# A routed and shared expert layer on one core: the last 64 columns of the shared expert in three packed passes, and the work around them in another order

## Chip, cores and metric

The program runs on one core of a Trainium2 chip. The metric is the device time of one execution in microseconds (us), lower is better; the time before is 655.39 us, the median of three runs.

## What is computed

Images are cut into patches and embedded, text rows are joined to them (16 sequences of 325 rows of 192), one linear attention layer follows, and then a feed-forward layer in which each row goes through 6 of 128 routed experts and, all of them, through one shared expert. Only the feed-forward layer matters here; its two products are

```python
gu = jnp.einsum('ech,ehf->ecf', xb, W_gate_up)
g, u = jnp.split(gu, 2, axis=-1)
inter = jax.nn.silu(g) * u
yb = jnp.einsum('eci,eih->ech', inter, W_down)
...
shared = jax.nn.silu(x @ Wsg) * (x @ Wsu) @ Wsd
return (routed + shared).reshape(B, S, H)
```

The shared expert is 928 wide: seven parts of 128 columns and a last one of 32, whose 32 gate and 32 up columns stand side by side as the "last 64 columns".

## The kernel before

Every factor is split into a high and a low part of a shorter float type (fp32r), and a product is made as hi x hi, hi x lo and lo x hi, summed in PSUM. The 192 inputs of a row are held as three moving operands: the first 128 as all_hiA and all_loA, and the other 64 as all_B, with the high parts on partitions 0 to 63 and the low parts on 64 to 127. A part of the shared expert's first product so takes five passes over the rows of a chunk: hiA with s_hi and s_lo, loA with s_hi, B with s_hi and s_lo (s_up, lines 1340 to 1356).

The 5200 rows go through the shared expert in 14 chunks. Chunk 0 (208 rows), 1 and 2 (384 rows each) are done "ahead", while the last image is still being normalized and the list of active experts is made; ten more go along with ten pairs of routed experts (together, one iteration of a loop for each pair), and the last one goes alone at the end (s_alone, with END), where its rows are added to what the experts have left in the result, loaded once all adds are done, by a product with the identity (s_add). Twenty of the 128 experts are active in this input.

Per chunk o and part m: TensorE makes the gate and up products (s_up); ScalarE takes silu of the gate into s_gate (s_silu, line 962); VectorE multiplies by up into s_inter (s_mul, 1850); ScalarE copies that into the high part s_in_hi (s_hi_part, 971) and VectorE subtracts for the low part s_in_lo (s_lo_part, 1862). For the last part both halves and a second copy of the high one go into the 96 rows of s_last. Then s_down (1358) multiplies 128 rows (a tile; three of them in a chunk, two in chunk 0) by s_dn for parts 0 to 6 and by s_dl for s_last, and the sum of the two halves of the bank goes out by ScalarE (s_half, 983) and VectorE (s_sum, 1870) into s_rows. A tile that takes over the bank of an earlier one waits for that one's s_sum. Two buffers each of s_gate and s_inter are used in turn, by m % 2.

Each engine runs its own instructions in the order in which they are written, and waits at semaphores; all order here is written by hand. GpSimd's queue gathers an expert's rows by the token list that VectorE has made (slots, slot_tokens; the tile slot_tok), scatter-adds the experts' results, and adds the chunks' s_rows into the result; SyncE's queue loads weights as soon as the list of active experts (rank, pick, order) is there.

Of the kernel before, what the change touches and what calls it, by code (L numbers as in the profile page):

```python
# [63 lines left out]
END = 3  # L64
PACKED_BANKS = (0, 6, 5, 2, 7, 0, 1, 2)
# [47 lines left out]
def build(nc, xp, txt, wtok, wgu, wdn, wsg, wsu, wsd, w_first, c_base, c_late,  # L113
# [5 lines left out]
    with ExitStack() as ctx:  # L119
# [17 lines left out]
        s_lo = keep("s_lo", [128, 2, 2 * IS], F32R)  # L137
        s_dn = keep("s_dn", [128, FM, 2 * D], F32R)
# [120 lines left out]
        s_inter = [sb(f"s_inter{i}", [128, WIDTH]) for i in range(2)]  # L259
        s_last = sb("s_last", [3 * LAST, WIDTH], F32R)  # L260
# [134 lines left out]
        s_lo_set = sem("s_lo_set")  # L395
        sd_hi_set = sem("sd_hi_set")
# [60 lines left out]

        s_end_ready = sem("s_end_ready")
        added_in = sem("added_in")
        stored = sem("stored")  # L460
        sg_mm = sem("sg_mm")
        su_mm = sem("su_mm")
# [39 lines left out]
        with nc.Block() as block:  # L502
# [294 lines left out]
            def _(act):  # L797
# [164 lines left out]
                def s_silu(o, width, m, alone=False):  # L962
                    act.wait_ge(sg_mm, SM * o + m + 1)
                    if alone == PACKED and m < FM:
# [3 lines left out]
                    act.activation(s_gate[m % 2][0:r, 0:width], up_banks(m, alone)[0][0:r, 0:width],  # L968
                                   ACT.Silu).then_inc(s_gate_ready, 1)

# [22 lines left out]
                def s_alone(o, so_far, width, tiles, stores):  # L993
                    s_silu(o, width, 0, True)
                    for m in range(1, SM):
                        s_silu(o, width, m, True)
                        s_hi_part(o, width, m - 1)
                    s_hi_part(o, width, SM - 1)
# [16 lines left out]
                s_silu(0, width, 1, PACKED)  # L1015
                normed(n2, h1, last)
# [14 lines left out]
                s_hi_part(0, width, 5)  # L1031
                s_silu(0, width, 7, PACKED)
                s_hi_part(0, width, 6)
# [12 lines left out]
                for m in range(3, SM):  # L1046
                    s_silu(1, width, m, ALONE)
                    s_hi_part(1, width, m - 1)
                s_hi_part(1, width, SM - 1)
# [17 lines left out]
                for m in range(2, SM):  # L1067
                    s_silu(2, width, m, ALONE)
                    s_hi_part(2, width, m - 1)
                s_hi_part(2, width, SM - 1)  # L1070
# [5 lines left out]
                def together(j):  # L1076
# [48 lines left out]
            def _(pe):  # L1125
# [214 lines left out]
                def s_up(o, data, width, m, alone=False, free=None):  # L1340
# [5 lines left out]
                    if m < FM:  # L1346
                        products = ((m * 128, 128, gate_bank, sg_mm), (UP + m * 128, 128, up_bank, su_mm))
                    else:
                        products = ((m * 128, 2 * LAST, gate_bank, sg_mm),)
# [42 lines left out]
                def s_alone(o, at, width, tiles, rows_out, loads):  # L1392
# [775 lines left out]
```

## Time and profile before

| what | value |
|---|---|
| time, median of three runs | 655.39 us (654.05 to 657.38) |
| profiled execution, its time | 654.27 us |
| profiled execution, its span | 652.4 us |
| granted TensorE clock, mean | 0.997 of the upper level |
| TensorE products, busy | 639.1 us (98%) |
| VectorE, busy | 505.6 us (77%) |
| ScalarE, busy | 377.5 us (58%) |
| GpSimd, busy | 223.6 us (34%) |

The span runs from the first to the last instruction of the profiled execution. Products are pipelined: a product's own time (0.34 us for 384 columns) is longer than the time to the next one, so that "busy" on TensorE says that the pipeline was filled, and what a product costs is the distance of two starts. An idle time in a row is that of the engine just before the instruction, and the name behind the arrow is what ended it.

### The profile page before, as it was taken

To read this page: it belongs to the slowest core of one execution; us is meant where nothing else is said; L and a number is where in the kernel's file an instruction comes from. 1 tells how busy PE (TensorE), PEld (TensorE's weight loads), DVE (VectorE), ACT (ScalarE), POOL (GpSimd) and SP (SyncE) were. 2 spreads that over 40 slices of the span, in tenths; PEclk is the share of its full clock that TensorE was granted. 3 is DMA by queue.
4 is the path that set the end of the run, shared out by engine and by line. 5 is a ranking of instruction groups with operands and counts; after the bars stand their busy time and mean duration, and the time that the engine had idled before them with its cause. 6 is when DMAs were issued, how large, how long until landed. Compare 5 with 4: busy or idle time off the path is not lost.

```text
span 652.4 us, 17464 instructions
## 1 busy us (share of the span) xinstructions
PE 639.1 (98%) x4877; PEld 618.1 (95%) x4878; DVE 505.6 (77%) x1553; ACT 377.5 (58%) x893; POOL 223.6 (34%) x326
## 2 busy tenths in 40 slices
PE   7999999999999999999999999999999999999997
PEld 7999999999999888889999999999999999999997
DVE  2568888888888888767878787878787878787863
ACT  1467676767766676535555555646464646464643
POOL 3233323333243210220343434343434343434340
PEclk9999999999999999999999999999999999999999
DMA  8356444555543333613454454545363635454452
GB/s 238 119 175 191 150 151 146 150 163 167 160 137 120 98 109 80 145 41 79 105 121 108 108 120 94 132 94 128 81 130 78 142 79 130 98 113 115 107 121 54
DMA packets 75044, 79.54 MB, mean 122 GB/s; under 512 B 6489, under 2 KB 66793, under 8 KB 75018
## 3 DMA queue, kind: packets, MB, share of 16 engines
q1 hardware_dynamic: 61498, 64.55, 33.4%
q0 software_dynamic: 11760, 12.31, 12.6%
q10 hardware_dynamic: 1760, 2.39, 1.2%
q8 instruction: 10, 0.16, 0.1%
q14 instruction: 16, 0.13, 0.1%
HBM read 51.91 MB, written 19.32 MB: 109 GB/s over the span
## 4 chain that ended last, share of the span: by engine, by line
PE 87%; DVE 5%; DMA 3%; issue 2%; ACT 1%; POOL 1%; ACTq 0%; DVEq 0%; POOLq 0%; SPq 0%
PE bank L1355 24%; PE bank L1320 12%; PE bank L1372 7%; PE bank L1131 6%; PE bank L1152 5%; PE bank L1212 4%; PE bank L1201 4%; PE bank L1373 3%; PE bank L1182 3%; PE bank L1334 2%; PE bank L1335 2%; PE bank L1336 2%; PE bank L1167 1%; PE bank L1170 1%; DMA base<-c_base 1%
## 5 line engine op out<-in xcount | busy, mean ns | idle before, releaser
L1859 DVE TENSOR_TENSOR s_inter<-s_gate,bank 128x384 f32<-128x384 f32 (+1 forms) x112 | 60.2, 539 | 43.4 <-PE bank L1355 35.0
L1372 PE MATMUL bank<-s_dn,s_in_hi 128*128 128x384 f32 (+1 forms) x287 | 87.6, 367 | 1.0 <-DVE s_in_lo L1867 1.0
L968 ACT ACTIVATE s_gate<-bank 128x384 f32<-128x384 f32 (+1 forms) x112 | 53.3, 477 | 58.1 <-PE bank L1355 58.1
L764 POOL DMA_INDIRECT result<-y_rows,put_idx x40 | 66.5, 1662 | 54.9 <-DVE y_rows L1846 39.3
L1355 PE MATMUL bank<-all_hiA,s_hi 128*128 (+4 forms) x210 | 73.8, 351 | 1.4 <-DVE s_inter L1859 1.3
L1373 PE MATMUL bank<-s_dn,s_in_lo 128*128 128x192 f32 (+1 forms) x287 | 72.1, 251 | 0.0
L1355 PE MATMUL bank<-all_B,s_hi 128*128 (+4 forms) x210 | 70.2, 334 | 0.0
L1355 PE MATMUL bank<-all_B,s_lo 128*128 (+4 forms) x210 | 70.2, 334 | 0.0
L1355 PE MATMUL bank<-all_loA,s_hi 128*128 (+4 forms) x210 | 70.0, 333 | 0.0
L1355 PE MATMUL bank<-all_hiA,s_lo 128*128 (+4 forms) x210 | 69.8, 332 | 0.0
L960 ACT ACTIVATE gate<-bank 116x192 f32<-116x192 f32 x80 | 26.5, 331 | 66.7 <-PE bank L1320 66.4
L1372 PEld LDWEIGHTS bank<-s_dn,s_in_hi 128*128 128x128 f32 (+1 forms) x287 | 53.8, 187 | 2.2 <-DVE s_in_lo L1867 1.8
L1373 PEld LDWEIGHTS bank<-s_dn,s_in_lo 128*128 128x128 f32 (+1 forms) x287 | 54.5, 190 | 0.0
L754 POOL DMA_INDIRECT x_rows<-yw_rows,get_idx x46 | 44.1, 959 | 27.3 <-POOL get_idx L750 20.3
L1867 DVE TENSOR_TENSOR s_in_lo<-s_inter,s_in_hi 128x384 fp32r<-128x384 f32 (+1 forms) x98 | 52.6, 537 | 0.7 <-ACT s_in_hi L976 0.6
L836 ACT ACTIVATE y<-h,shift,rstd 128x192 f32<-128x192 f32 (+4 forms) x96 | 45.5, 538 | 11.4 <-POOL shift L684 11.2
L976 ACT ACTIVATE s_in_hi<-s_inter 128x384 fp32r<-128x384 f32 (+1 forms) x98 | 49.5, 505 | 2.9 <-DVE s_inter L1859 2.9
L1822 DVE TENSOR_TENSOR gu_lo<-raw_gu,gu_hi 128x928 fp32r<-128x928 f32 x42 | 46.9, 1117 | 1.0 <-ACT gu_hi L942 1.0
L1334 PE MATMUL bank<-down_hi,inter_hi 116*96 116x192 f32 x160 | 42.5, 266 | 0.0
L1320 PE MATMUL bank<-x_st,gu_lo 128*116 128x192 f32 x160 | 42.4, 265 | 0.0
L1320 PE MATMUL bank<-x_loA,gu_hi 128*116 128x192 f32 x160 | 42.4, 265 | 0.0
L1320 PE MATMUL bank<-x_hiA,gu_lo 128*116 128x192 f32 x160 | 42.3, 264 | 0.0
(242 smaller groups left out, 2116.7 us busy)
## 6 DMA issues: line engine op xcount, KB each, us to landing
raw_gu<-wgu SPq DMA_DIRECT2D x22, 464.0 KB, 3.7
raw_gu<-wgu SPq DMA_DIRECT2D x44, 232.0 KB, 4.9
patches<-xp SPq DMA_DIRECT2D x14, 588.0 KB, 4.4
down_w<-wdn SPq DMA_DIRECT2D x22, 348.0 KB
result<-s_rows POOLq DMA_DIRECT2D x12, 288.0 KB, 7.0
result<-h SPq DMA_DIRECT2D x16, 192.0 KB
yw_rows<-y SPq DMA_DIRECT2D x16, 192.0 KB
all_hiA<-y_hiA SPq DMA_DIRECT2D x16, 162.5 KB, 2.6
```

The source lines that it names most:

```text
L764: pool.indirect_dma_start(acc[:, :], bass.IndirectOffsetOnAxis(ap=put_idx[:, h:h + 1], axis=0), y_rows[:, h, :], None, compute_op=ALU.add) ...
L836: ins = act.activation(c["y"][0:r, t, 0:cols], h[0:r, t, 0:cols], ACT.Identity, bias=c["shift"][0:r, t:t + 1], scale=c["rstd"][0:r, t:t + 1])
L968: act.activation(s_gate[m % 2][0:r, 0:width], up_banks(m, alone)[0][0:r, 0:width], ACT.Silu).then_inc(s_gate_ready, 1)
L976: act.activation(s_in_hi[:, m, 0:width], s_inter[m % 2][:, 0:width], ACT.Copy).then_inc(s_hi_ready, 1)
L1320: mm = pe.matmul(ps, w, x[:, :], start=i == 0, stop=i == 4)
L1334: pe.matmul(ps, inter_hi[:, m, rows], w_hi[:, m, :], start=m == 0, stop=False)
L1355: mm = pe.matmul(ps[0:r, 0:width], w, x, start=i == 0, stop=i == 4)
L1372: pe.matmul(bank[0:r, 0:2 * D], s_in_hi[:, m, rows], s_dn[:, m, :], start=m == 0, stop=False)
L1373: pe.matmul(bank[0:r, 0:D], s_in_lo[:, m, rows], s_dn[:, m, 0:D], start=False, stop=False)
L1822: dve.tensor_tensor(gu_lo[n % 2][:, h, :], raw_gu[n % 2][:, h, :], gu_hi[n % 2][:, h, :].bitcast(F32), ALU.subtract).then_inc(gu_split, 1)
L1859: dve.tensor_tensor(s_inter[m % 2][0:r, 0:width], s_gate[m % 2][0:r, 0:width], up, ALU.mult).then_inc(s_inter_ready, 1)
L1867: dve.tensor_tensor(lo_part, s_inter[m % 2][0:r, 0:width], hi_part.bitcast(F32), ALU.subtract).then_inc(s_lo_ready, 1)
```

## The change

The five passes of the last 64 columns become three. A new weight tile s_we holds, side by side, the high and the low parts of those columns (64 and 64), so that hiA and B each meet both in one pass of 128 columns; loA needs the high ones only. The products with the high columns are then in rows 0 to 63 of the bank, those with the low ones in rows 64 to 127, and they have to be added: ScalarE copies the upper rows (s_ends_part) into the free upper half of s_inter's second buffer (s_ends), VectorE adds the lower ones (s_ends_sum), and silu and product go on from there. The product of s_last with s_dl in tile 0 is moved into tile 1's work (after four of its seven parts in the loop and in chunks 1 and 2, after six in the last chunk; in chunk 0 behind the transposes for the expert list). The orders of ScalarE and VectorE are rewritten around it; in the loop the expert's gated rows and the split of x now go ahead of tile 0's sum.

```diff
+        s_we = keep("s_we", [128, 2, 4 * LAST], F32R)
...
+        s_ends = s_inter[FM % 2][2 * LAST:4 * LAST, :]
...
@@ ScalarE
+                def s_ends_part(o, width, alone=False):
+                    act.wait_ge(s_ends_mm, o + 1)
+                    act.wait_ge(s_lo_ready, SM * o + FM - 1)
+                    act.activation(s_ends[:, 0:width], up_banks(FM, alone)[0][2 * LAST:4 * LAST, 0:width],
+                                   ACT.Copy).then_inc(s_ends_half, 1)
...
+                act.wait_ge(s_lo_set, 2 * PIECES)
+                act.activation(s_we[:, :, 0:2 * LAST], s_hi[:, :, FM * 128:FM * 128 + 2 * LAST], ACT.Copy)
+                act.activation(s_we[:, :, 2 * LAST:4 * LAST], s_lo[:, :, FM * 128:FM * 128 + 2 * LAST],
+                               ACT.Copy).then_inc(s_we_set, 1)
                 normed(n2, h1, last)
...
                     silu(j, 1, 2)
-                    s_silu(o, WIDTH, 7)
+                    s_ends_part(o, WIDTH)
                     inter_part(j, 1, 0)
                     s_hi_part(o, WIDTH, 6)
+                    s_silu(o, WIDTH, 7)
+                    silu(j, 1, 3)
                     s_hi_part(o, WIDTH, 7)
-                    silu(j, 1, 3)
+                    inter_part(j, 1, 1)
+                    split_x(j, 2)
                     s_half(o, PER_PAIR * j + ADDED_AHEAD, WIDTH, TILES, 0)
-                    split_x(j, 2)
-                    inter_part(j, 1, 1)
                     gu_part(j, 2, 1)
                     down_part(j, 2)
                     s_half(o, 0, WIDTH, TILES, 1)
@@ TensorE, s_up
+                    if m == FM:
+                        pe.wait_ge(s_we_set, 1)
+                        pe.matmul(gate_bank[:, 0:width], s_we[:, 0, :], data[0], start=True, stop=False)
+                        pe.matmul(gate_bank[0:2 * LAST, 0:width], s_we[:, 0, 0:2 * LAST], data[1], start=False, stop=False)
+                        pe.matmul(gate_bank[:, 0:width], s_we[:, 1, :], data[2], start=False, stop=True).then_inc(s_ends_mm, 1)
+                        return
...
+                def s_down_all(o, width, tiles, alone):
+                    s_down(o, width, tiles, 0, alone, range(FM - 1))
+                    s_down(o, width, tiles, 1, alone, range(END_AT))
+                    s_down(o, width, tiles, 0, alone, range(FM - 1, SM))
+                    s_down(o, width, tiles, 1, alone, range(END_AT, SM))
+                    s_down(o, width, tiles, 2, alone)
...
@@ TensorE, s_alone
-                    for t in range(tiles):
-                        s_down(o, width, tiles, t, END, bank_free=(y_ready, rows_out) if t == 1 else None)
-                        if t > 0:
-                            s_add(t - 1, loads)
-                    s_add(tiles - 1, loads)
+                    s_down(o, width, tiles, 0, END, range(FM - 1))
+                    s_down(o, width, tiles, 1, END, range(FM - 1), bank_free=(y_ready, rows_out))
+                    s_down(o, width, tiles, 0, END, range(FM - 1, SM))
+                    s_down(o, width, tiles, 1, END, range(FM - 1, SM))
+                    s_add(0, loads)
+                    s_down(o, width, tiles, 2, END)
+                    s_add(1, loads)
+                    s_add(2, loads)
...
@@ TensorE, together
-                    s_down(o, WIDTH, TILES, 0)
+                    s_down(o, WIDTH, TILES, 0, parts=range(FM))
                     turn_rows(j, 2)
                     count_rows(j, 4, 0)
-                    s_down(o, WIDTH, TILES, 1)
+                    s_down(o, WIDTH, TILES, 1, parts=range(END_AT))
+                    s_down(o, WIDTH, TILES, 0, parts=range(FM, SM))
+                    s_down(o, WIDTH, TILES, 1, parts=range(END_AT, SM))
                     down(j, 1, 0)
@@ VectorE
+                def s_ends_sum(o, width, alone=False):
+                    dve.wait_ge(s_ends_half, o + 1)
+                    dve.tensor_tensor(s_ends[:, 0:width], up_banks(FM, alone)[0][0:2 * LAST, 0:width], s_ends[:, 0:width],
+                                      ALU.add).then_inc(s_ends_ready, 1)
...
                     gated(j, 1, 2)
-                    s_mul(o, WIDTH, 7)
+                    s_ends_sum(o, WIDTH)
                     inter_low(j, 1, 0)
                     s_lo_part(o, WIDTH, 6)
+                    s_mul(o, WIDTH, 7)
+                    gated(j, 1, 3)
                     s_lo_part(o, WIDTH, 7)
-                    gated(j, 1, 3)
+                    inter_low(j, 1, 1)
+                    split_x(j, 2)
                     s_sum(o, WIDTH, TILES, 0)
-                    split_x(j, 2)
-                    inter_low(j, 1, 1)
```

END_AT is 4, LAST 32, FM 7 and SM 8. Three places show what moved; "bank" is a PSUM bank, numbers behind a name tell buffers apart.

TensorE in the pair loop, around the last 64 columns of a chunk (all_hiA, all_loA, all_B are the moving operands), before and now:

```order
L1320 MATMUL bank0<-x_st_131,gu_lo1_139 116x192
L104 REGISTER_ALU
L1355 MATMUL bank5<-all_hiA,s_hi 64x384
L1355 MATMUL bank5<-all_hiA,s_lo 64x384
L1355 MATMUL bank5<-all_loA,s_hi 64x384
L1355 MATMUL bank5<-all_B,s_hi 64x384
L1355 MATMUL bank5<-all_B,s_lo 64x384
L1312 REGISTER_ALU
L1320 MATMUL bank1<-x_hiA_129,gu_hi1_134 116x192
```

```order
L1354 MATMUL bank0<-x_st_131,gu_lo1_139 116x192
L105 REGISTER_ALU
L1383 MATMUL bank5<-all_hiA,s_we 128x384
L1384 MATMUL bank5<-all_loA,s_we 64x384
L1385 MATMUL bank5<-all_B,s_we 128x384
L1346 REGISTER_ALU
L1354 MATMUL bank1<-x_hiA_129,gu_hi1_134 116x192
```

Two passes are gone; in the first and the third the stationary side is now 128 columns wide.

ScalarE in chunk 0, from the copy of part 5 to the weights of the last image but one (s_gate is silu's result, countT the image's counts, w_rows the weights of the routed rows; the 128x384 rows belong to chunk 1), before and now:

```order
L976 ACTIVATE s_in_hi_115<-s_inter1_120 128x208
L968 ACTIVATE s_gate1_118<-bank2 32x208
L976 ACTIVATE s_in_hi_115<-s_inter0_119 128x208
L968 ACTIVATE s_gate0_117<-bank5 128x384
L873 ACTIVATE countT<-bank4,room_89 128x326
L875 ACTIVATE room_89<-bank4,room_89 128x1
L978 ACTIVATE s_last_121<-s_inter1_120 32x208
L980 ACTIVATE s_last_121<-s_inter1_120 32x208
L968 ACTIVATE s_gate1_118<-bank0 128x384
L864 ACTIVATE w_rows_83<-w_raw_81,w_inv_93 128x128 x2
L864 ACTIVATE w_rows_83<-w_raw_81,w_inv_93 69x128
L991 ACTIVATE s_rows_122<-bank7 104x192
```

```order
L995 ACTIVATE s_in_hi_115<-s_inter1_120 128x208
L987 ACTIVATE s_inter1_120<-bank2 64x208
L995 ACTIVATE s_in_hi_115<-s_inter0_119 128x208
L980 ACTIVATE s_gate1_118<-s_inter1_120 32x208
L980 ACTIVATE s_gate0_117<-bank5 128x384
L880 ACTIVATE countT<-bank4,room_89 128x326
L882 ACTIVATE room_89<-bank4,room_89 128x1
L997 ACTIVATE s_last_121<-s_inter1_120 32x208
L999 ACTIVATE s_last_121<-s_inter1_120 32x208
L980 ACTIVATE s_gate1_118<-bank0 128x384
L871 ACTIVATE w_rows_83<-w_raw_81,w_inv_93 128x128 x2
L871 ACTIVATE w_rows_83<-w_raw_81,w_inv_93 69x128
```

The copy of the upper 64 rows comes new behind part 5's, silu of the last 32 rows goes behind part 6's copy, and all behind it stands after both.

VectorE at the end of chunk 1 (le and slot_tok are the slot counts and the token list of the first expert, gu_lo the low part of its weights, s_rows tile 0's sum), before and now:

```order
L1792 TENSOR_SCALAR le_153,before_154<-bank4,rest 96x325
L476 TENSOR_LOAD order_150
L476 ISA x2
L1799 ISA
L1799 TENSOR_TENSOR tok_155<-before_154,tok_base_132 96x2
L1802 SCALAR_TENSOR_TENSOR past_156<-tok_155,slot_no_157 96x2
L1805 TENSOR_TENSOR slot_tok_158<-tok_155,past_156 96x2
L1859 TENSOR_TENSOR s_inter1_120<-s_gate1_118,bank0 32x384
L1867 TENSOR_TENSOR s_in_lo_116<-s_inter0_119,s_in_hi_115 128x384
L1867 TENSOR_TENSOR s_last_121<-s_inter1_120,s_last_121 32x384
L1822 TENSOR_TENSOR gu_lo0_138<-raw_gu0_125,gu_hi0_133 128x928
L1874 TENSOR_TENSOR s_rows_122<-bank7,s_rows_122 128x192
```

```order
L1902 TENSOR_TENSOR s_inter1_120<-bank0,s_inter1_120 64x384
L1914 TENSOR_TENSOR s_inter1_120<-s_gate1_118,s_inter1_120 32x384
L1922 TENSOR_TENSOR s_last_121<-s_inter1_120,s_last_121 32x384
L1841 TENSOR_SCALAR le_153,before_154<-bank4,rest 96x325
L483 TENSOR_LOAD order_150
L483 ISA x2
L1848 ISA
L1848 TENSOR_TENSOR tok_155<-before_154,tok_base_132 96x2
L1851 SCALAR_TENSOR_TENSOR past_156<-tok_155,slot_no_157 96x2
L1854 TENSOR_TENSOR slot_tok_158<-tok_155,past_156 96x2
L1871 TENSOR_TENSOR gu_lo0_138<-raw_gu0_125,gu_hi0_133 128x928
L1929 TENSOR_TENSOR s_rows_122<-bank7,s_rows_122 128x192
```

The count of slots and the token list, which stood ahead of the last part's product, now stand behind it and its subtraction.

## Rows read from the trace of the kernel before

**Rows 1.** Windows: stretch: length, busy us (instructions) of each engine, granted clock, DMA share, GB/s.

```profile
218.00:293.00 75.00, 69.95 (x476) 64.61 (x474) 56.66 (x196) 42.79 (x106) 13.64 (x19) 1.00 0.35 94
...
427.40:460.90 33.50, 33.50 (x262) 33.08 (x262) 26.63 (x66) 18.84 (x42) 13.99 (x14) 1.00 0.49 111
...
628.30:652.40 24.10, 20.37 (x122) 19.32 (x120) 9.51 (x20) 8.85 (x20) 6.31 (x6) 1.00 0.33 68
```

**Rows 2.** Chain that ended last, pair loop: start us, us, what.

```profile
430.38 1.82 PE bank L1355 x10
463.88 1.82 PE bank L1355 x10
```

**Rows 3.** Timeline, one pair iteration: start us, us, engine, line, instruction [idle before, releaser].

```profile
448.88 0.35 PE L1355 MATMUL bank<-all_hiA,s_hi 128*64 x1
...
449.08 0.13 PEld L1355 LDWEIGHTS bank<-all_loA,s_hi 128*64 128x64 f32 x1
...
449.78 0.25 PE L1320 MATMUL bank<-x_hiA,gu_hi 128*116 128x192 f32 x1
...
449.98 0.48 ACT L968 ACTIVATE s_gate<-bank 32x384 f32<-32x384 f32 x1 [0.56 <-PE bank L1355]
...
452.79 0.27 PE L1379 MATMUL bank<-s_dl,s_last 96*128 96x192 f32 x1
...
453.26 0.45 PE L1372 MATMUL bank<-s_dn,s_in_hi 128*128 128x384 f32 x1
...
455.47 0.29 PE L1334 MATMUL bank<-down_hi,inter_hi 116*96 116x192 f32 x1
...
456.23 0.36 DVE L1874 TENSOR_TENSOR s_rows<-bank,s_rows 128x192 f32<-128x192 f32 x1 [0.44 <-ACT s_rows L991]
```

**Rows 4.** Weight loads by form: times run, busy us, mean ns, idle before.

```profile
L1355 PEld LDWEIGHTS bank<-all_hiA,s_lo 128*128 128x128 f32 x196 | 37.2, 190 | 0.0
```

**Rows 5.** Timeline, ScalarE ahead of the last image's normalization.

```profile
234.11 1.43 ACT L836 ACTIVATE y<-h,shift,rstd 128x192 f32<-128x192 f32 x3 [0.84 <-POOL shift L684]
```

**Rows 6.** Timeline, chunk 0 of the shared expert and the list of active experts.

```profile
245.49 0.37 DVE L1867 TENSOR_TENSOR s_in_lo<-s_inter,s_in_hi 128x208 fp32r<-128x208 f32 x1
...
245.72 0.42 PE L1355 MATMUL bank<-all_hiA,s_hi 128*128 128x384 f32 x1 [0.61 <-DVE s_inter L1859]
...
245.89 0.47 ACT L968 ACTIVATE s_gate<-bank 128x384 f32<-128x384 f32 x1
...
248.88 0.33 ACT L991 ACTIVATE s_rows<-bank 104x192 f32<-104x192 f32 x1
...
250.53 0.28 DVE L1941 TENSOR_SCALAR pick<-iota,place 128x128 f32<-128x128 f32 x1
...
251.44 0.38 PE L1447 MATMUL bank<-pick,ecol 128*1 128x128 f32 x2
```

**Rows 7.** Timeline, the end of chunk 1.

```profile
261.79 0.55 DVE L1867 TENSOR_TENSOR s_in_lo<-s_inter,s_in_hi 128x384 fp32r<-128x384 f32 x1
...
262.25 0.55 DVE L1792 TENSOR_SCALAR_CACHE_REDUCE le<-bank,rest 96x325 bf16<-96x325 f32 x1
...
267.46 0.36 DVE L1874 TENSOR_TENSOR s_rows<-bank,s_rows 128x192 f32<-128x192 f32 x1
...
267.87 0.44 PE L1372 MATMUL bank<-s_dn,s_in_hi 128*128 128x384 f32 x1
```

**Rows 8.** Timeline, the end of chunk 2.

```profile
289.43 0.36 DVE L1874 TENSOR_TENSOR s_rows<-bank,s_rows 128x192 f32<-128x192 f32 x1 [0.61 <-ACT s_rows L991]
...
290.38 0.36 PE L1372 MATMUL bank<-s_dn,s_in_hi 128*128 128x384 f32 x1
```

**Rows 9.** Timeline, the last pair iteration and the chunk behind it.

```profile
626.31 0.16 DVE L1805 TENSOR_TENSOR slot_tok<-tok,past 96x2 f32 x1
...
645.81 0.59 PE L1386 MATMUL bank<-added_rows,ident 128*128 128x192 f32 x2 [0.29 <-DMA added_rows<-result]
```

**Rows 10.** Chain that ended last, its end.

```profile
642.83 2.94 DMA added_rows<-result
```

More of the change, by code:

```diff
@@ L64 @@
 END = 3
+END_AT = 4
 PACKED_BANKS = (0, 6, 5, 2, 7, 0, 1, 2)
@@ L994, in s_alone @@
                     s_silu(o, width, 0, True)
-                    for m in range(1, SM):
+                    for m in range(1, FM):
                         s_silu(o, width, m, True)
                         s_hi_part(o, width, m - 1)
-                    s_hi_part(o, width, SM - 1)
+                    s_hi_part(o, width, FM - 1)
+                    s_ends_part(o, width, True)
+                    s_silu(o, width, FM, True)
+                    s_hi_part(o, width, FM)
                     for t in range(tiles):
@@ L1045, in _ @@
                 weights(last)
-                for m in range(3, SM):
+                for m in range(3, FM):
                     s_silu(1, width, m, ALONE)
                     s_hi_part(1, width, m - 1)
-                s_hi_part(1, width, SM - 1)
+                s_hi_part(1, width, FM - 1)
+                s_ends_part(1, width, ALONE)
+                s_silu(1, width, FM, ALONE)
+                s_hi_part(1, width, FM)
                 act.wait_ge(h1_out, 32 * B)
@@ L1066, in _ @@
                 pairs = load_pairs(act, act_n)
-                for m in range(2, SM):
+                for m in range(2, FM):
                     s_silu(2, width, m, ALONE)
                     s_hi_part(2, width, m - 1)
-                s_hi_part(2, width, SM - 1)
+                s_hi_part(2, width, FM - 1)
+                s_ends_part(2, width, ALONE)
+                s_silu(2, width, FM, ALONE)
+                s_hi_part(2, width, FM)
                 first_k = load_first(act, act_n)
@@ L1354, in s_up @@
                         for i, (x, w) in enumerate(passes):
-                            mm = pe.matmul(ps[0:r, 0:width], w, x, start=i == 0, stop=i == 4)
+                            mm = pe.matmul(ps[:, 0:width], w, x, start=i == 0, stop=i == 4)
                         mm.then_inc(done, 1)
@@ L1433, in _ @@
                 s_up(1, data_1, AHEAD[1][1], 1, ALONE, 7)
-                s_down(0, width, tiles, 0, PACKED, range(4, SM))
+                s_down(0, width, tiles, 0, PACKED, range(4, FM))
                 pe.wait_ge(set_dve, 1)
@@ L1443, in _ @@
                 mm.then_inc(full_turned, 1)
+                s_down(0, width, tiles, 0, PACKED, range(FM, SM))
                 s_down(0, width, tiles, 1, PACKED)
@@ L1453, in _ @@
                 s_up(1, data_1, width, 7, ALONE)
-                for t in range(tiles):
-                    s_down(1, width, tiles, t, ALONE)
+                s_down_all(1, width, tiles, ALONE)
                 at, width, tiles = AHEAD[2]
@@ L1474, in _ @@
                 s_up(2, data, width, 7, ALONE)
-                for t in range(tiles):
-                    s_down(2, width, tiles, t, ALONE)
+                s_down_all(2, width, tiles, ALONE)
                 pe.wait_ge(big_out, 48 * B)
@@ L1878, in s_alone @@
                     s_mul(o, width, 0, True)
-                    for m in range(1, SM):
+                    for m in range(1, FM):
                         s_mul(o, width, m, True)
                         s_lo_part(o, width, m - 1)
-                    s_lo_part(o, width, SM - 1)
+                    s_lo_part(o, width, FM - 1)
+                    s_ends_sum(o, width, True)
+                    s_mul(o, width, FM, True)
+                    s_lo_part(o, width, FM)
                     for t in range(tiles):
```

46 lines of the change are left out of this document (29 added, 17 removed).

## The prediction

> **What bounds the kernel now.** I read the table of windows first. In one iteration of the pair loop (the stretch from 427.4 us) TensorE is busy 33.50 of 33.50 us, VectorE 26.63 and ScalarE 18.84, and the granted clock is 1.00, the upper of its two levels [rows 1]. The ten iterations are alike: the same ten passes begin 33.50 us apart [rows 2]. There every TensorE instruction taken out shortens the kernel, as long as the others keep up. Two stretches are not so: from 218 to 293 us (the last image and the three chunks of the shared expert done ahead) TensorE is busy 69.95 of 75.00 us, and in the last 24.10 us 20.37 [rows 1]. There the timeline and the chain of waits must say which engine ends each wait.
>
> The profiled execution has a span of 652.4 us and a time of 654.27 us; the median of the three runs, 655.39 us, is 1.12 us above that. The sum is made against the span.
>
> **Two passes fewer.** In the loop the five passes of the last 64 columns start at 448.88 and the next product at 449.78 us: 0.18 us each [rows 3]. Ten passes with 128 columns took 1.82 us with their tail, again 0.18 each [rows 2]: the width of the stationary side does not show in the spacing. Three passes in place of five save 2 x 0.175 = **0.35 us** in each chunk of 384 rows. The next weight load of 64 columns began with the pass before it and took 0.13 us, less than the 0.18 of the pass [rows 3]; with 128 columns a load takes 0.19 [rows 4], and such passes still come every 0.18.
>
> The Trainium skill, page "TensorE: Matmul & The Clock Gate", section "Part 2: What happens when you issue a matmul", says that the spacing in a stream of load and product pairs is set by both, and that a load's time grows with its columns. By the loads alone the edit would save 5 x 0.13 - (2 x 0.19 + 0.13) = 0.14 us a chunk. The rows above speak for the 0.35, since both widths run at the same spacing; the 0.14 is a rival below.
>
> **The longer chain, in the loop.** What was silu, product, copy, subtraction becomes copy of the upper 64 rows (ScalarE), sum (VectorE), silu, product, copy, subtraction. I give 0.48 us to a ScalarE step [rows 3] and 0.55 to a VectorE step [rows 7], and let each wait for what stands ahead of it in its engine's order. The third pass ends at 449.6; copy to 450.1; sum to 450.7; silu behind two other copies, 450.85 to 451.3; product behind two subtractions, 451.55 to 452.1; copy to 452.65; second copy and subtraction to 453.2. The product of s_last stood at 452.79 and the second tile began at 453.26 [rows 3]. Now the second tile begins 0.35 for the passes and 0.11 for the product itself earlier, at 452.80, and four of its seven parts lie ahead of s_last's product. From 453.26 to 455.47 are seven parts and that one product: 0.30 a part. So the product is due at 452.80 + 1.20 = 454.0, 0.8 us after its data. Cover holds; without it each iteration would pay the difference. The gated rows of the expert (moved ahead of the first tile's sum, with the split of x) are ready by some 454.3, and the product that reads them is due at 455.47 - 0.35 = 455.1. One more step on each engine, 0.48 and 0.55, fits into idle time of 14.7 and 6.9 us per iteration [rows 1]. Loop: **-0.35 us** per iteration.
>
> The later work of the iteration moves the other way. ScalarE reaches the half of the second tile some 0.3 us later than before in the iteration's own time, since the split, the gated rows and the first half now stand behind the longer chain; VectorE waits for it (sum at 456.23, idle 0.44 before it [rows 3]), and behind that stand the weights' low parts and the token list of the pair's last expert. For the next iteration there is slack. For the last one there is not, see the end.
>
> **The copies into s_we.** Two ScalarE steps of 128 columns, at most 0.5 us together, ahead of the last image's normalization; ScalarE sat idle 0.84 us there, waiting for GpSimd [rows 5]. Cost 0; without that cover 0.5.
>
> **Chunk 0.** Here TensorE was waiting already: 0.61 us for a product of VectorE [rows 6], which the change leaves where it was. So its two narrower passes bring nothing. But ScalarE runs without slack. Its silu of chunk 1 stood at 245.89. Now the new copy needs the subtraction that ends at 245.86, takes 0.34, the sum 0.36, and the silu of the last rows begins at 246.69: the silu of chunk 1 comes at 246.93, **1.04 us** later, and with it the counts, the weights and the half of tile 0 (248.88 before). VectorE's ranking of the experts stands behind that tile's sum. It made pick at 250.53 to 250.81, and now would at 251.85. TensorE needed pick at 251.44 without a wait; its own order lets it come at about 251.6, as s_last's product now stands behind the transposes. It waits until 251.93: **+0.49 us**.
>
> **Chunk 1.** VectorE used to do the token list before the last product, and TensorE waited for it. Now the product goes first. From the subtraction that ends at 262.34 the new chain is 0.48 + 0.55 + 0.48 + 0.55 + 0.48 + 0.55 and six hand-overs of 0.04 (as from 645.77 to 645.81 below): it ends near 265.7. Behind it stand the count of slots and the token list (1.34 us from 262.25 on [rows 7]), the low part of a weight half (1.12) and only then the sum of the first tile, which ended at 267.82 [rows 7]. New: 265.65 + 1.34 + 1.12 + 0.36 = 268.5. The third tile takes over the first tile's bank and waits for that sum: from 267.87 to 268.53, **+0.66 us**. What TensorE no longer waits earlier it waits here.
>
> **Chunk 2.** The same: the chain ends about 0.75 us later, and the sum of tile 0 moves from 289.43 to 290.18. Tile 2 went on at 290.38 without a wait [rows 8]; now it waits until 290.60: **+0.22 us**.
>
> **The end.** The last rows are loaded when all scatter-adds are done; that load landed at 642.83 + 2.94 = 645.77 us [rows 10], TensorE had waited 0.29 us for it, and went on at 645.81 [rows 9]. What goes ahead of it is GpSimd's chain of gathers and adds, which begins with the token list of the last pair at 626.31 [rows 9]. So the end follows VectorE's token list of iteration ten, and that iteration's 0.35, like those of the last chunk, become a longer wait for the load.
>
> Sum: +0.49 + 0.66 + 0.22 (ahead) - 9 x 0.35 (loop) + 0.3 (token list) = **-1.5 us**: span 650.9, the profiled execution 652.8, the median **653.9 us**. Measurements of this kernel tell a change from none at about 0.5%, 3.3 us.
>
> **Rivals.**
> 1. The ahead stage hides the longer chain. For it: I place steps to 0.1 us, and several engines wait there. Against: ScalarE and VectorE stand nearly gapless in the part I followed. With 0 in place of the 1.37, -2.85: 652.5 us. If there its passes pay too (another 0.7) and the wait of 0.61 in [rows 6] goes, -4.2: 651.2 us.
> 2. Loads set the spacing: 0.14 a chunk. +1.37 - 9 x 0.14 + 0.3 = +0.4: 655.8 us. Against it, the equal spacing in rows 2 and 3. The same holds if the change doesn't do what it says, with packed passes that take longer.
> 3. Slower: s_last's product stalls in every iteration. Its chain changes engine six times; a VectorE step that comes late by one low part of a weight half (1.1 us) would do it. It decides when the chain is 0.8 us later than I have it, and costs more than the passes save from 1.15 us on. At 1.7 us later each iteration is 0.55 longer: 1.4 + 10 x 0.55 = +7: 662 us. Against it: VectorE idles 6.9 us per iteration, and nothing that long stands ahead of these steps.
>
> **Chances.** Forecast 0.58, rival 1 0.26, rival 2 0.07, rival 3 0.09. Faster by over 0.5% (below 652.1) is most of rival 1 and the lower edge of the forecast, 0.26; slower by over 0.5% is most of rival 3, 0.07; the rest, 0.67, is within. The range takes in rival 1 and the unknown hand-overs of the forecast: 650.9 to 656.2.
>
> **What would show it.** Right: iterations of 33.15 us; no wait of TensorE for s_last in the loop; in the ahead stage new waits ahead of the product that reads pick and, about 1.6 us, ahead of tile 2 of chunk 1; at the end a wait of about 1.7 us for the added rows. Wrong: iterations that stay at 33.5 or grow, or a loop that starts no later than before.

## The result, and the profile after

The changed kernel takes 658.0 us (median of 20 runs, 655.1 to 660.9) where the kernel before takes 655.5 (20 runs beside them): 1.0036 of it, with an interval of 1.0023 to 1.0050. It is slower by 2.5 us, where I had forecast 1.5 us less. The profiled execution after took 657.81 us with a span of 656.1, against 654.27 and 652.4 before, so the two spans, 3.7 us apart, can be compared stage by stage. Up to the product that waits 0.61 us in chunk 0 [rows 6] they agree: 245.72 before, 245.77 after.

| stretch | before, us | after, us | difference | forecast |
|---|---|---|---|---|
| from that product to the loop's mark (296.46, now 300.59) | 50.74 | 54.82 | +4.08 | +1.37 |
| nine iterations, mark to mark | 301.35 | 298.67 | -2.68 | -3.15 |
| last mark (597.81, now 599.26) to the product of the added rows | 48.00 | 48.66 | +0.66 | +0.3 |
| from there to the end of the span | 6.59 | 8.18 | +1.59 | 0 |

The mark is the same row in each iteration, ten passes of 1.82 us in the chain that ended last; with rows 2 it is the row that comes 33.50 us apart. The table leaves out the 0.05 us by which the first product stands later.

The chain of the kernel after, first, third and last mark (start us, us, what):

```profile
300.59 1.82 PE bank L1392 x10
...
366.92 1.82 PE bank L1392 x10
...
599.26 1.81 PE bank L1392 x10
```

An iteration is now 33.19 us long on average. The loop does what was forecast of it, nearly; what was lost lies around it.

TensorE at the end of chunk 1, timeline of the kernel after (to be held against rows 7, where tile 2 began at 267.87 without a wait):

```profile
266.83 0.33 PE L1416 MATMUL bank<-s_dl,s_last 96*128 96x192 f32 x1 [0.96 <-DVE s_last L1922]
...
267.86 0.27 PE L1416 MATMUL bank<-s_dl,s_last 96*128 96x192 f32 x1
269.45 0.44 PE L1409 MATMUL bank<-s_dn,s_in_hi 128*128 128x384 f32 x1 [1.31 <-DVE s_rows L1929]
...
270.74 0.58 PE L1409 MATMUL bank<-s_dn,s_in_hi 128*128 128x384 f32 x1
271.12 0.36 PE L1410 MATMUL bank<-s_dn,s_in_lo 128*128 128x192 f32 x1
271.28 0.57 PE L1409 MATMUL bank<-s_dn,s_in_hi 128*128 128x384 f32 x1
...
272.88 0.41 PE L1416 MATMUL bank<-s_dl,s_last 96*128 96x192 f32 x1
...
277.43 0.30 PE L1335 MATMUL bank<-ident,x_rows 96*128 96x96 f32 x1 [0.48 <-DMA x_rows<-yw_rows,get_idx]
```

Three things are to be seen. The wait for tile 0's sum is there (1.31 us; I had 1.6). Behind it a part of tile 2 (the two products of one of its seven parts) takes 0.54 us (270.74 to 271.28), against 0.29 ahead of the waits. And the first expert's gathered rows, which nobody had waited for, end a wait at 277.43.

Windows of the kernel after, same place (columns as in rows 1):

```profile
269.00:270.00 1.00, 0.55 (x3) 0.55 (x4) 1.00 (x3) 0.00 (x0) 0.17 (x1) 0.98 0.28 87
270.00:271.00 1.00, 1.00 (x5) 1.00 (x5) 0.43 (x1) 0.00 (x0) 0.83 (x1) 0.50 0.28 88
...
272.00:273.00 1.00, 1.00 (x6) 1.00 (x5) 0.00 (x0) 0.00 (x0) 0.62 (x1) 0.50 0.60 174
273.00:274.00 1.00, 1.00 (x7) 1.00 (x7) 0.00 (x0) 0.83 (x2) 0.00 (x0) 0.81 0.65 181
274.00:275.00 1.00, 1.00 (x7) 1.00 (x6) 0.95 (x2) 0.83 (x4) 0.00 (x0) 1.00 0.28 81
```

From 270 to 273.4 us the granted clock is 0.50, the lower of its two levels (1.2 GHz): TensorE had waited 0.96 and 1.31 us just ahead of it. In the kernel before the clock is 1.00 throughout this stretch [rows 1].

The chain of the kernel after, through the end of chunk 1:

```profile
263.90 0.56 DVE s_inter L1902
264.49 0.53 ACT s_gate L980
265.04 0.56 DVE s_inter L1914
265.62 0.53 ACT s_last L997
266.18 0.33 DVE s_last L1922
...
267.94 0.17 DVE slot_tok L1854
...
268.37 0.82 POOL get_idx L757
...
271.68 5.70 DMA x_rows<-yw_rows,get_idx
```

This is the path that ended last: the new chain of the last part step by step, behind it the token list (at 267.94; before, it was made at 263.43, 1.18 us behind the count of slots at 262.25 in rows 7), and behind that GpSimd's gather, whose second half lands 5.70 us after its issue, at 277.38.

The same three steps in the kernel before, timeline:

```profile
263.43 0.16 DVE L1805 TENSOR_TENSOR slot_tok<-tok,past 96x2 int32<-96x2 f32 x1
...
266.59 1.64 POOL L754 DMA_INDIRECT x_rows<-yw_rows,get_idx  x1 [0.30 <-issue]
...
273.62 0.25 PE L1301 MATMUL bank<-ident,x_rows 96*128 96x96 f32 x1
```

That gather landed 6.4 us after its issue, at 273.0, and TensorE came to its rows at 273.62: it had 0.6 us to spare, and the change made it 4.4 us later.

At the end the same pattern stands, on TensorE, timeline of the kernel after:

```profile
645.80 0.35 PE L1416 MATMUL bank<-s_dl,s_last 96*128 96x192 f32 x1 [0.51 <-DVE s_last L1922]
...
647.92 0.59 PE L1431 MATMUL bank<-added_rows,ident 128*128 128x192 f32 x2 [1.36 <-DMA added_rows<-result]
...
649.46 0.57 PE L1409 MATMUL bank<-s_dn,s_in_hi 128*128 128x384 f32 x1
649.84 0.36 PE L1410 MATMUL bank<-s_dn,s_in_lo 128*128 128x192 f32 x1
650.00 0.57 PE L1409 MATMUL bank<-s_dn,s_in_hi 128*128 128x384 f32 x1
...
651.81 1.06 PE L1431 MATMUL bank<-added_rows,ident 128*128 128x192 f32 x4
```

The wait for the added rows is 1.36 us (I had 1.7; before 0.29 [rows 9]). Tile 2, which is put behind it, runs at 0.54 us a part again, and from the first product of the added rows to the last four it takes 3.89 us; before it took 2.52 (645.81 to 648.33).

The clock is lost more often, not only in this profile. Each run lists its mean granted clock: of the 69 runs of the kernel before that stand beside the experiments 26 have 1.000 and 7 have 0.995 or less, with a mean of 0.9979; of the 20 runs of the kernel after none is above 0.997, 17 have 0.995 or less, and the mean is 0.9936. (A mean of 0.997 need not mean a loss in these stages: the profiled execution before has it, and its clock is low only from 14 to 17 us, where that of the execution after is low too, and from 652 us on, behind the last product.)

### The profile page after: what moved, and what is told of

Same layout as the page of the kernel before. It is cut to its first block, busy times and chain, and to the rows that moved or that the text cites. A ratio compares the mean times of both kernels' runs of the same rounds, so it can differ in the third digit from the quotient of the medians.

```text
span 656.1 us, 17553 instructions
## 1 busy us (share of the span) xinstructions
PE 638.5 (97%) x4849; PEld 618.7 (94%) x4850; DVE 512.2 (78%) x1567; ACT 389.3 (59%) x909; POOL 224.0 (34%) x326
## 4 chain that ended last, share of the span: by engine, by line
PE 81%; DVE 6%; issue 3%; DMA 3%; ACT 2%; POOL 1%; DVEq 1%; POOLq 0%; ACTq 0%; SPq 0%
PE bank L1392 21%; PE bank L1354 12%; PE bank L1165 6%; PE bank L1409 6%; PE bank L1186 5%; PE bank L1246 4%; PE bank L1235 4%; PE bank L1216 3%; PE bank L1410 3%; PE bank L1368 2%; PE bank L1369 2%; PE bank L1370 2%; PE bank L1201 1%; PE bank L1204 1%; PE bank L1181 1%
## 5 line engine op out<-in xcount | busy, mean ns | idle before, releaser
L1409 PE MATMUL bank<-s_dn,s_in_hi 128*128 128x384 f32 (+1 forms) x287 | 90.4, 373 | 2.1 <-DVE s_rows L1929 1.8
L1914 DVE TENSOR_TENSOR s_inter<-s_gate,bank 128x384 f32<-128x384 f32 (+1 forms) x98 | 52.8, 539 | 32.9 <-PE bank L1392 29.5
L771 POOL DMA_INDIRECT result<-y_rows,put_idx x40 | 59.9, 1496 | 54.4 <-DVE y_rows L1895 38.7
L980 ACT ACTIVATE s_gate<-bank 128x384 f32<-128x384 f32 (+1 forms) x98 | 46.8, 479 | 50.6 <-PE bank L1392 50.5
L1392 PE MATMUL bank<-all_hiA,s_hi 128*128 (+2 forms) x196 | 69.1, 352 | 0.6 <-DVE s_inter L1914 0.6
L1392 PE MATMUL bank<-all_B,s_hi 128*128 (+2 forms) x196 | 65.5, 334 | 0.0
L1392 PE MATMUL bank<-all_B,s_lo 128*128 (+2 forms) x196 | 65.4, 334 | 0.0
L1392 PE MATMUL bank<-all_loA,s_hi 128*128 (+2 forms) x196 | 65.3, 333 | 0.0
L1392 PE MATMUL bank<-all_hiA,s_lo 128*128 (+2 forms) x196 | 65.1, 332 | 0.0
L1354 PE MATMUL bank<-x_st,gu_hi 128*116 128x192 f32 x160 | 42.2, 264 | 0.0
```

The source lines that it names most:

```text
L771: pool.indirect_dma_start(acc[:, :], bass.IndirectOffsetOnAxis(ap=put_idx[:, h:h + 1], axis=0), y_rows[:, h, :], None, compute_op=ALU.add) ...
L980: act.activation(s_gate[m % 2][own, 0:width], gate_in[0:r, 0:width], ACT.Silu).then_inc(s_gate_ready, 1)
L1354: mm = pe.matmul(ps, w, x[:, :], start=i == 0, stop=i == 4)
L1392: mm = pe.matmul(ps[:, 0:width], w, x, start=i == 0, stop=i == 4)
L1409: pe.matmul(bank[0:r, 0:2 * D], s_in_hi[:, m, rows], s_dn[:, m, :], start=m == 0, stop=False)
L1914: dve.tensor_tensor(s_inter[m % 2][0:r, 0:width], s_gate[m % 2][own, 0:width], up, ALU.mult).then_inc(s_inter_ready, 1)
```

## Experiments

All are edits of the changed kernel. Times are medians; a ratio is to the kernel before, run on the same chip.

**Products in TensorE's waits, chunk 1.** Nothing of the result changes; twelve products more are made.

```diff
-                    s_down(o, width, tiles, 0, alone, range(FM - 1, SM))
+                    s_down(o, width, tiles, 0, alone, range(FM - 1, FM))
+                    if o == 1:
+                        fill(psum[2], 5)
+                    s_down(o, width, tiles, 0, alone, range(FM, SM))
                     s_down(o, width, tiles, 1, alone, range(END_AT, SM))
+                    if o == 1:
+                        fill(psum[2], 7)
                     s_down(o, width, tiles, 2, alone)
```

> The changed kernel, with twelve products that nobody reads, into a free bank, put where TensorE waits in chunk 1: five ahead of s_last's product, seven ahead of tile 2. They take time that is waited away, 0.18 us each. Theory G (the first expert's gather sets the end of this stage): the granted clock stays 1.00 through 268 to 276 us, tile 2's 15 products take 2.4 us in place of 3.4, but the x_rows products still start at about 277.4, since the token list is where it was; the wait for x_rows grows from 0.5 to about 2 us; time as the changed kernel, 658.0 within 0.5. Rival C (the fallen clock is what this stage lost): the x_rows products start 1.7 us earlier and the time is 656.3.

657.1 us, ratio 1.0025 (1.0000 to 1.0050): a median between what theory and rival had, so that it decides neither way. Timeline, TensorE (this execution runs 2.7 us later from its first microseconds on, so that 279.30 stands for 276.6):

```profile
272.14 0.44 PE L1409 MATMUL bank<-s_dn,s_in_hi 128*128 128x384 f32 x1
...
274.23 0.27 PE L1416 MATMUL bank<-s_dl,s_last 96*128 96x192 f32 x1
...
279.30 0.30 PE L1335 MATMUL bank<-ident,x_rows 96*128 96x96 f32 x1 [1.25 <-DMA x_rows<-yw_rows,get_idx]
```

The clock stays 1.00 in this chunk, tile 2 goes from 272.14 to 274.23 in 2.1 us (3.4 in the profile above, 269.45 to 272.88), and yet TensorE gains 0.8 us only: the wait for the gather grows from 0.48 to 1.25. The gather was the limit, as theory G has it; and since it landed 0.8 us sooner here (4.88 us after its issue, in place of 5.70), that is all of what was gained. But the slow clock lies hardly less deep: in three other executions with this order (the next experiment, the one with tile 2 first, and the one without the move) TensorE came to x_rows without any wait, 32.3, 31.0 and 32.3 us after the product in chunk 0 (31.7 in the profile above, 27.9 before), since the clock had stayed low for 3.4 to 6.8 us. Two limits lie on top of each other, and taking one away leaves the other.

**Products in TensorE's waits, last chunk.**

```diff
+                    fill(psum[4], 2)
                     s_down(o, width, tiles, 0, END, range(FM, SM))
                     s_down(o, width, tiles, 1, END, range(FM - 1, SM))
+                    fill(psum[4], 7)
                     s_add(0, loads)
```

> The changed kernel, with nine products that nobody reads put where TensorE waits in the last chunk: two ahead of s_last's product, seven ahead of the first product of the added rows. Theory (at the end the waits pull the clock down, and tile 2, behind them, pays): added_rows still lands at about 647.9, the granted clock stays 1.00, tile 2 and the last products take 2.9 us in place of 4.7, and the time is 656.4 (1.6 less than the changed kernel). Rival (the tail is slow for another reason, the clock column only a companion): 658.0, as before the fill.

657.0 us, ratio 1.0023 (0.9999 to 1.0047): 1 us less by the medians, which these intervals do not part from none. The trace does (timeline, TensorE):

```profile
649.08 0.59 PE L1435 MATMUL bank<-added_rows,ident 128*128 128x192 f32 x2
...
651.60 0.84 PE L1435 MATMUL bank<-added_rows,ident 128*128 128x192 f32 x4
```

2.52 us from the one to the other, as before the change, and 6.62 us to the end of the span (655.7) in place of 8.18. From the last s_last product to the added rows are 1.49 us (647.59 to 649.08), where the changed kernel had 1.64; only TensorE is not idle in them. That fits the theory, idle time that lowers the clock and a clock that makes the tail longer, but one execution does not prove it here. With waits of 0.51 and 1.36 us the clock fell in the changed kernel, with 0.50 and 1.22 in the experiment before, and with 0.51 and 1.38 in the next one it did not. Chunk 1 is the stronger evidence: of the profiled executions that kept both of its waits unfilled (0.63 to 0.97 and 1.31 us) all five lost the clock there, and the one with products in them did not.

The Trainium skill, page "TensorE: Matmul & The Clock Gate", section "Part 1: The HAM clock gate", says that the throttled clock is the default and that activity releases it. This trace agrees, with 0.29 us a part behind the filled waits (649.77 to 650.06) against 0.54 in the changed kernel; the full clock behind the unfilled waits of the next experiment shows that short waits need not bring the lower one.

**Order in chunk 1.**

```diff
                 s_ends_sum(1, width, ALONE)
+                slots(0, 0, 1)
                 s_mul(1, width, 7, ALONE)
+                slot_tokens(0, 0)
                 s_lo_part(1, width, 7)
-                slots(0, 0, 1)
-                slot_tokens(0, 0)
-                gu_low(0, 0, 0)
                 s_sum(1, width, tiles, 0, ALONE)
+                gu_low(0, 0, 0)
                 gu_low(0, 0, 1)
@@ ScalarE
-                gu_part(0, 0, 0)
                 s_half(1, 16, width, tiles, 0, ALONE)
+                gu_part(0, 0, 0)
                 gu_part(0, 0, 1)
```

> The changed kernel, with VectorE's and ScalarE's order at the end of chunk 1 rewritten: the slot count goes into VectorE's idle time behind the sum of the two halves, the token list behind the product (some 1.7 us earlier), and tile 0's half and sum go ahead of the splitting of the expert's weights. Theory G: tile 2 starts at about 268.0 in place of 269.45 and at the full clock, but the x_rows products follow the gather, 1.7 us earlier: time 656.3. Rival C (waits and clock of TensorE in this chunk are the loss): with both gone the x_rows products start 3.5 us earlier: 654.5. Rival that neither matters: 658.0.

655.5 us, ratio 1.0002 (0.9979 to 1.0025), again between the theory's 656.3 and rival C's 654.5. Timeline, TensorE:

```profile
267.18 0.36 PE L1416 MATMUL bank<-s_dl,s_last 96*128 96x192 f32 x1 [1.21 <-DVE s_last L1922]
...
268.35 0.45 PE L1409 MATMUL bank<-s_dn,s_in_hi 128*128 128x384 f32 x1
...
275.59 0.30 PE L1335 MATMUL bank<-ident,x_rows 96*128 96x96 f32 x1 [1.34 <-DMA x_rows<-yw_rows,get_idx]
```

Tile 2 starts without a wait and the clock stays 1.00, but the x_rows products come 1.8 us earlier, not 3.5, with the token list 1.6 earlier (266.39): they follow it, as G says. What the profiled execution gains beyond that has nothing to do with this edit: the clock did not fall at its end, though the wait for the added rows was 1.38 us.

**Tile 2 ahead of the added rows.**

```diff
-                    s_add(0, loads)
                     s_down(o, width, tiles, 2, END)
+                    s_add(0, loads)
                     s_add(1, loads)
```

> The changed kernel, with tile 2 of the last chunk put ahead of the first product of the added rows, so that TensorE works while that load is under way. Theory (the tail pays its wait and then its clock): the 15 products run from 646.4 to 648.7 at the full clock, the six products of the added rows follow at once, their halves and sums go one behind the other, and the span ends some 3 us earlier: 655.0. Rival (the tail's end is set by the three stores that follow, or by the halves and sums): about 657.

655.8 us, ratio 0.9996 (0.9977 to 1.0015). From the loop's first mark to the end of the span are 352.7 us in place of 355.5: 2.8 less, where I had said 3; by the medians it is 2.2, between theory and rival.

**The loop alone.** The three chunks ahead and the last one are made as before the change.

```diff
-                    if m == FM:
+                    if m == FM and alone:
...
+                            mm = pe.matmul(gate_bank[0:2 * LAST, 0:width], w, x, start=i == 0, stop=i == 4)
+                        mm.then_inc(s_ends_mm, 1)
+                        return
+                    if m == FM:
...
-                s_down_all(1, width, tiles, ALONE)
+                for t in range(tiles):
+                    s_down(1, width, tiles, t, ALONE)
```

> Packed passes and the new order only in the ten iterations of the loop; the three chunks ahead and the last one with five passes, silu straight from the bank, and the old order of all engines. If the change's two halves are as the traces say (the loop gains 0.33 us an iteration, the ahead stage and the tail lose), the loop begins where it did before (about 296.5), each iteration takes 33.15, the token list of the last iteration is 0.6 us late in its iteration, and the time is 655.5 - 3.0 + 0.6 = 653.1 (ratio 0.996). Rival (the gain in the loop is used up at the end, since the load of the added rows follows GpSimd's chain and TensorE then waits with a falling clock): 655.

653.9 us, ratio 0.9972 (0.9954 to 0.9991), between the 653.1 expected and the rival's 655. The change pays where the passes set the pace, and it was the other stages that turned it round. The loop begins at 296.95 (before 296.46), and the wait for the added rows is 1.06 us, with no fall of the clock in this execution.

**s_last's product not moved, in the loop.**

```diff
-                    s_down(o, WIDTH, TILES, 0, parts=range(FM))
+                    s_down(o, WIDTH, TILES, 0)
                     turn_rows(j, 2)
                     count_rows(j, 4, 0)
-                    s_down(o, WIDTH, TILES, 1, parts=range(END_AT))
-                    s_down(o, WIDTH, TILES, 0, parts=range(FM, SM))
-                    s_down(o, WIDTH, TILES, 1, parts=range(END_AT, SM))
+                    s_down(o, WIDTH, TILES, 1)
```

> The changed kernel, in the loop with s_last's product back at the end of tile 0, ahead of the turning of x and of tile 1. By my count of the chain (s_last ready 0.5 us ahead of its product in the changed kernel, at 423.24 against 423.79, and the product due 1.5 us earlier without the move) TensorE waits 0.9 to 1.0 us in every iteration: iterations of 34.1 us, time 667 to 668, more if the clock falls with the waits. Rival (the engines' orders take up the slack): iterations of 33.2, time 658.

666.8 us (two runs), ratio 1.0174 (1.0140 to 1.0209). TensorE's waits in this kernel (us in total, times, longest):

```profile
PE bank L1416 <- DVE s_last L1920: 12.0, 13, 1.0
```

Ten of these waits, 10.1 us, lie in the loop: a microsecond in each iteration. That is rival 3's mechanism, made to happen: the longer chain is hidden only because the product was moved.

**Two passes back.** Two passes of 64 columns are made ahead of the packed ones, and overwritten.

```diff
                         pe.wait_ge(s_we_set, 1)
+                        for half in range(2):
+                            pe.matmul(gate_bank[0:2 * LAST, 0:width], s_lo[:, half, FM * 128:FM * 128 + 2 * LAST], data[2 * half],
+                                      start=True, stop=True)
```

> The changed kernel, with two passes of 64 columns back ahead of the three packed ones (their sums are overwritten by the first packed pass), all else as changed. If a pass costs its spacing of 0.175 us whatever its width, the loop's iterations are 33.50 us again and the time is 658.0 + 10 x 0.35 = 661.5. Rival (the packed passes' wider weight loads set their spacing, so that two narrow passes hide in part behind them): 0.14 to 0.2 an iteration, 659.5 to 660.

659.9 us, ratio 1.0073 (1.0049 to 1.0098). Timeline, TensorE:

```profile
452.99 0.35 PE L1384 MATMUL bank<-all_hiA,s_lo 128*64 x1
453.18 0.34 PE L1384 MATMUL bank<-all_B,s_lo 128*64 x1
453.35 0.33 PE L1386 MATMUL bank<-all_hiA,s_we 128*128 x1
453.52 0.34 PE L1387 MATMUL bank<-all_loA,s_we 128*64 x1
453.70 0.34 PE L1388 MATMUL bank<-all_B,s_we 128*128 x1
```

Narrow or wide, a pass comes 0.17 to 0.19 us after the last one. Iterations are 33.49 us (marks at 300.73 and 602.17), 0.31 more than with three passes: neither the 0.35 nor the 0.14 to 0.2, but nearer to the first. The 0.05 lie in the first packed pass: in the changed kernel, where it comes behind narrower products, the second one follows it after 0.25 us (418.58, 418.83), here, behind a pass of 384 columns, after 0.17; before the change the second of the five passes followed after 0.20 (448.88, 449.08). The total, 1.9 us more by the medians and not 3.5, is less than the iterations ask for. In the two profiled executions it is 2.2 us: 2.8 more in nine iterations, and 0.8 less behind the added rows, since the clock did not fall there in this one.

**The order repaired.** Chunk 0's list of active experts and ranking ahead of the last part's chain, chunk 1's token list back at its old place with a part of chunk 2 to cover the chain, tile 0's sums ahead of the splits and lists, and at the end all parts ahead of the s_last products and added rows.

```diff
+                slots(0, 0, 1)
+                slot_tokens(0, 0)
                 s_lo_part(1, width, 6)
...
+                s_down_all(1, width, tiles, ALONE, lambda: s_up(2, data_2, AHEAD[2][1], 0, ALONE))
...
+                    s_down(o, width, tiles, 2, END, range(FM))
+                    for t in range(tiles):
+                        s_down(o, width, tiles, t, END, range(FM, SM))
+                    for t in range(tiles):
+                        s_add(t, loads)
```

> The changed kernel with the order repaired where it lost: in chunk 0 the counts, the list of active experts and the ranking ahead of the last part's chain; in chunk 1 the token list where it was before, tile 0's half and sum ahead of the weights' splits, and chunk 2's part 0 ahead of s_last's product on TensorE, so that the chain is covered; the turning of the first gathered rows one part later; in chunk 2 tile 0's sum ahead of the token list; at the end all tiles' parts ahead of the s_last products and of the added rows. Theory (all that was lost is order): the loop begins at about 295.5, 5 us earlier than in the changed kernel, nothing over 0.6 us is waited for between 245 and 296, the granted clock stays 1.00, the tail after the last part takes 2 to 3 us less; time 650 (ratio 0.992). Rival (the longer chain costs wherever it is put, the gather or the stores set the end anyway): 653 to 654.

653.5 us, ratio 0.9961 (0.9941 to 0.9982): this expectation missed. The time is the rival's; the next experiment shows that its reason, a chain that costs wherever it is put, is not. Timeline, TensorE:

```profile
275.40 0.42 PE L1393 MATMUL bank<-all_hiA,s_hi 128*128 128x384 f32 x1 [3.00 <-DVE s_inter L1919]
```

TensorE ran into the next cover. Chunk 2's first product of VectorE stands behind the splitting of the expert's down weights, and that stood still 2.89 us for their load, which landed at 272.4; in the kernel before nobody on TensorE had needed it. Again the clock fell behind the wait.

**The down weights later.**

```diff
                 gu_part(0, 0, 1)
-                down_part(0, 0)
...
                     s_hi_part(2, width, m - 1)
+                    if m == 4:
+                        down_part(0, 0)
```

with VectorE's down_low(0, 0) moved the same way.

> The kernel of the experiment before (order repaired), with the splitting of the first expert's down weights, for which ScalarE and VectorE stood still until 272.4 us and TensorE behind them 3.0 us, moved behind part 4 of chunk 2. Theory (the last wait of this stage hung on that load, and the clock fell behind it): no wait of TensorE over 0.7 us between 245 and 296, the granted clock 1.00 there, the loop begins 3 to 4 us earlier than in the experiment before, by its own start; time 650 (ratio 0.992). Rival (the gather of the first expert's rows is next, 1 to 2 us behind): 652.

650.6 us, ratio 0.9923 (0.9900 to 0.9945). From the product in chunk 0 to the loop's mark are 49.4 us, less than the 50.7 of the kernel before; the tail is 5.0 us from the added rows' first product (644.58) to the end (649.6). It beats both kernels, the one before by 5.1 us.

## Why the prediction was wrong, point by point

**Two passes fewer: right, a little too large.** 0.30 us an iteration where I had 0.35. From pass to pass the spacing does not follow the width of the weights, and only the first packed pass is 0.05 dearer than a narrow one; the rival that weight loads set it (0.14) fell. The Trainium skill, page "TensorE: Matmul & The Clock Gate", section "Part 2: What happens when you issue a matmul", has the spacing set by load and product together; the loads alone, as I weighed them in the prediction, would have given the 0.14, and the packed passes at 0.17 to 0.18 us decide against that here.

**The longer chain in the loop: right.** No wait in any iteration. s_last is ready 0.55 us ahead of its product (423.24 and 423.79), where I had 0.8; without the move each iteration waits 1.0.

**Chunk 0: right in kind, too small.** pick came 1.43 us later and not 1.04 (silu of the last rows, which I gave 0.24 us, held ScalarE for 0.40, from 246.78 to 247.18), and TensorE reached the product that reads it at 252.30, 0.86 later. It waited 0.62 us already for the list of active experts, which I had not put down, and 0.20 for pick itself.

**Chunk 1: the step that failed.** I wrote: "What TensorE no longer waits earlier it waits here", and gave it 0.66. It cost 2.95: 0.86 us late at the product that reads pick, TensorE was 3.81 late at the x_rows products (277.43, before 273.62). The term I had summed was about right, for tile 2 began 0.72 later than chunk 0 explains (269.45, before 267.87); 1.44 came in tile 2 itself and 0.79 between it and the gathered rows. Two things were left out.

The first: I put the token list behind the chain and asked only what it delays on VectorE, the sum of tile 0. But GpSimd's gather starts with that list. It came 4.5 us later, and with 5.7 us from issue to landing, its rows became the path. Shown by the third experiment (x_rows 1.8 us earlier with the list 1.6 earlier) and the first (a full clock, and a longer wait for the gather).

The second: a wait is not worth its own length only. Behind 0.96 and 1.31 us of waiting the clock fell to 0.50, and tile 2 took 3.4 us from its first to its last product, for 2.1 before and in the first experiment.

**Chunk 2:** waits of 0.37 and 0.45 us behind the chain, 0.41 us net from 3.72 late at its first packed pass to 4.13 at its last product; forecast 0.22.

**The end: the wait right, its price missed.** "Become a longer wait for the load" is what happened (1.36 us). I priced only the arrival of the load. Tile 2, behind it, ran at the lower clock: 1.59 us. The second experiment agrees, and the third shows that it need not happen every time. The token list of iteration ten was 0.57 us late and not 0.3.

So of 5.2 us between forecast and outcome, 2.7 lie ahead of the loop, 0.5 in the loop, 0.4 in the last token list and 1.6 in the tail. My third rival had the right sign for the wrong place: it lost time in the loop, where cover held. What stays open: how the 4.1 us ahead of the loop divide into gather and clock in an average run, since the two lie within a microsecond of each other and vary by as much.

## What to carry to other kernels

A chain made longer is paid for by all that is queued behind it: go through each engine's queue to the first transfer that starts there, and ask when its data are needed. Two waits close together on TensorE, such as the 0.96 and 1.31 us here, should be priced with the work right behind them at half speed as well; independent products put into them cost nothing (tile 2 began no later in the first experiment), and work put ahead of the wait gained 2.8 us at the end. After each repair look for the next cover that it uses up, as the down weights here.

## What the runs showed of the hardware

The same wait does not always cost the clock. With 1.31 us of waiting in chunk 1 the granted clock was 0.50 for 3.4 us in one execution and for 6.8 in another (second experiment); at the end waits of 1.36 us were followed by the lower clock in the changed kernel, and a wait of 1.38 us by none in the third experiment. What stood ahead of the wait seems to count: waits without such a neighbour (the loop alone and two passes back at the end, 1.06 and 1.28; chunk 1 of the first and third experiments, 1.25 for x_rows, 1.21 and 1.34) were followed by no fall in any of these five places, while two waits close behind each other, as the 0.96 and 1.31 us above or the 0.51 and 1.36 at the end, were followed by one in seven of eight. No experiment varied this alone.

Half a gather (96 rows) landed between 2.6 and 5.9 us after its issue in the execution after, with a median of 5.0, so that the 5.70 of the path is no exception; the second half took 6.4 in the kernel before, where nobody waited for it.
